# The end of the last batch rebuilt, and x added to the output by adding DMAs

### What does this kernel compute?

```python
def reference(x, Wqkv_w, Wqkv_b, out_w, out_b, router_w, e_bias, W_gate, W_up, W_down, shared_gate, shared_up, shared_down):
    xn = _layernorm(x, axis=-1)                     # x: (8, 512, 512) f32
    # attention, 16 heads of 32
    qkv = (xn @ Wqkv_w.T + Wqkv_b).reshape(b, s, 3, H, HD)
    q, k, v = (qkv[:, :, 0], qkv[:, :, 1], qkv[:, :, 2])
    attn = softmax(einsum('bthd,bshd->bhts', q, k) / sqrt(HD))
    ctx = einsum('bhts,bshd->bthd', attn, v).reshape(b, s, d)
    s = ctx @ out_w.T + out_b
    # routed experts (32, 4 of them a token) and a shared expert
    g = _silu(_L0_ffn_ref(xn, router_w, e_bias, W_gate, W_up, W_down, shared_gate, shared_up, shared_down))
    return x + s * g
```

### What was edited?

In batches 1 to 7, GpSimd no longer adds x to the finished output in slots 1 and 3 of j = 1 and j = 2, and x is no longer loaded for it. In slot 4 of these two groups GpSimd issues a DMA that adds two tiles of x (512 KB) from DRAM onto the output in place, and SyncE's store at j = 2 waits for both. For the last batch the output has four PSUM banks of its own (the two of mx, the two aux), 512 columns wide. The parts of the context that are ready are multiplied in slots 2 to 7 of the last group, and only the last quarter after it. The gate's Silu on ScalarE comes behind the last context instead of ahead of it, all four tiles of x are loaded behind the last group, and the output is stored in four DMAs, one a tile.

```diff
@@ -1035,11 +1035,16 @@
     att_done = sem("c_att_done")
     y_done = sem("c_y_done")
     y_stored = sem("c_y_stored")
+    x_added = sem("c_x_added")
+    last_done = sem("c_last_done")
+    last_gated = sem("c_last_gated")
 
     x_v = x.rearrange("(b t p) d -> b p t d", p=P, t=TT)
     acc_v, acc2_v = (rows[0:T, :].rearrange("(b t p) d -> b p t d", p=P, t=TT) for rows in acc_rows)
     out_v = out.rearrange("(b t p) d -> b p t d", p=P, t=TT)
 
+    last_out = [mx[:, 0, :], mx[:, 1, :], aux[0][:], aux[1][:]]
+
     def rows(h, part):
 
         part = 2 - part if h % 2 else part
@@ -1049,8 +1054,11 @@
 
 
     BANK = {"x0": 0, "max1": 0, "x1": 1, "x2": 0, "q": 1, "max0": 1, "k": 0, "x3": 1}
-    TAIL = tuple(f"t{n}" for n in range(2 * TT))
-    BANK.update({use: (n + 1) % 2 for n, use in enumerate(TAIL)})
+    TAIL = ("t0", "t1")
+    BANK.update({"t0": 1, "t1": 0})
+
+    LAST_OUT = {2: ((0, (0, 1)),), 3: ((1, (0, 1)),), 4: ((2, (0, 1)),), 5: ((3, (0, 1)),),
+                6: ((0, (2,)), (1, (2,))), 7: ((2, (2,)), (3, (2,)))}
     PROLOGUE = (0, 1, 0, 1, 0, 1, 0, 1, 0, 1)
     SLOT_OF_X = {0: 0, 1: 1, 2: 2, 7: 3}
 
@@ -1213,10 +1221,10 @@
                              .rearrange("o h (t s) -> o (h t) s", s=P), part[pair][:].bitcast(F32)
                              ).then_inc(neg_stacked[pair], 16)
 
-        def load_x(b, tt):
+        def load_x(tt):
             if tt >= 2:
-                sp.wait_ge(y_done, TT * b + tt - 1)
-            sp.dma_start(xin[tt % 2][:], x_v[b, :, tt]).then_inc(xin_loaded[tt % 2], 16)
+                sp.wait_ge(y_done, tt - 1)
+            sp.dma_start(xin[tt % 2][:], x_v[B - 1, :, tt]).then_inc(xin_loaded[tt % 2], 16)
 
         for pair in range(2):
             stack_up(0, 0, 1, 0, pair)
@@ -1240,20 +1248,13 @@
                 for a in range(2):
                     stack_rows(a, (j + 1) % 2, 1)
             stack_max(1, BANK["max1"], turn(b, j, "max1") + 1, j % 2)
-            if j == 3:
-                for tt in range(2):
-                    load_x(b, tt)
-            if j == 1 and outs:
-                load_x(b - 1, 2)
             if has(b, j, "q"):
                 stack_up(0, BANK["q"], turn(b, j, "q") + 1, j % 2, 0)
             if j == 2 and outs:
-                sp.wait_ge(y_done, TT * b)
+                sp.wait_ge(x_added, 32 * b)
                 sp.dma_start(out_v[b - 1], gate[:]).then_inc(y_stored, 16)
             if has(b, j, "max0"):
                 stack_max(0, BANK["max0"], turn(b, j, "max0") + 1, (j + 1) % 2)
-            if j == 1 and outs:
-                load_x(b - 1, 3)
             if has(b, j, "k"):
                 stack_up(1, BANK["k"], turn(b, j, "k") + 1, j % 2, 0)
             if j == 1:
@@ -1264,11 +1265,12 @@
                                  ).then_inc(x_turned, 16)
 
         over_groups(sp, step)
-        for tt in (2, 3):
-            load_x(B - 1, tt)
-        sp.wait_ge(y_done, TT * B)
-        sp.dma_start(out_v[B - 1], gate[:]).then_inc(y_stored, 16)
-        sp.wait_ge(y_stored, 16 * B)
+        for tt in range(TT):
+            load_x(tt)
+        for tt in range(TT):
+            sp.wait_ge(y_done, tt + 1)
+            sp.dma_start(out_v[B - 1, :, tt], gate[:, tt, :]).then_inc(y_stored, 16)
+        sp.wait_ge(y_stored, 16 * (B - 1 + TT))
         sp.wait_ge(x_turned, 32 * B)
 
     def scalar(act):
@@ -1369,11 +1371,11 @@
                     ctx_high(g - 1, (j - 1) % G)
 
         over_groups(act, step)
-        open_gate(B - 1)
         head_out(UNITS - 2, G * B - 1, 1, 2)
         head_out(UNITS - 1, G * B - 1, 1, 3)
         invert(G * B - 1, 1)
         ctx_high(G * B - 1, G - 1)
+        open_gate(B - 1)
 
     def vector(dve):
         def high_probs(unit, pair):
@@ -1483,9 +1485,13 @@
         head_out(UNITS - 1, G * B - 1, 3)
         normalise(G * B - 1, 1)
         ctx_low_part(G * B - 1, G - 1)
-        for use in TAIL:
-            tt, half = divmod(int(use[1:]), 2)
-            output(B - 1, half, tt, BANK[use], made(B - 1, G - 1, use))
+        for tt, at in enumerate(last_out):
+            dve.wait_ge(last_done, tt + 1)
+            dve.tensor_tensor(at, at, o_bias[:], ALU.add).then_inc(att_done, 1)
+            if tt == 0:
+                dve.wait_ge(gate_done, B)
+            dve.wait_ge(att_done, 2 * TT * (B - 1) + tt + 1)
+            dve.tensor_tensor(gate[:, tt, :], at, gate[:, tt, :], ALU.mult).then_inc(last_gated, 1)
 
     def gpsimd(pool):
         def low_probs(unit, pair):
@@ -1493,27 +1499,28 @@
             pool.tensor_tensor(p_lo[pair][:], probs[pair][:], p_hi[pair][:].bitcast(F32), ALU.subtract
                                ).then_inc(plo_done, 1)
 
-        def result(b, tt, bank, read):
-            pool.wait_ge(aux_read[bank], read)
-            pool.wait_ge(xin_loaded[tt % 2], 16 * (2 * b + tt // 2 + 1))
+        def result(tt):
+            pool.wait_ge(xin_loaded[tt % 2], 16 * (tt // 2 + 1))
             pool.tensor_tensor(gate[:, tt, :], gate[:, tt, :], xin[tt % 2][:], ALU.add).then_inc(y_done, 1)
 
         def step(b, j):
             g = G * b + j
             for s in range(2 * GH):
                 h, pair = divmod(s, 2)
+                if s == 4 and j in (1, 2) and has(b, 1, "x0"):
+                    pool.wait_ge(aux_read[BANK["x2"]], turn(b, j, "x2") + 1)
                 low_probs(GH * g + h, pair)
                 if s == 2 and j == 3:
                     pool.wait_ge(acc_loaded, 16 * (b + 1))
                     pool.dma_start(gate[:], acc2_v[b], accum_op=ALU.add).then_inc(acc_added, 16)
-                if s in (1, 3) and j in (1, 2) and has(b, 1, "x0"):
-                    use = f"x{s - 1}"
-                    result(b - 1, product(j, s - 1)[3], BANK[use], turn(b, j, use) + 1)
+                if s == 4 and j in (1, 2) and has(b, 1, "x0"):
+                    two = slice(2 * (j - 1), 2 * j)
+                    pool.dma_start(gate[:, two, :], x_v[b - 1, :, two], accum_op=ALU.add).then_inc(x_added, 16)
 
         over_groups(pool, step)
         for tt in range(TT):
-            use = TAIL[2 * tt + 1]
-            result(B - 1, tt, BANK[use], turn(B - 1, G - 1, use) + 1)
+            pool.wait_ge(last_gated, tt + 1)
+            result(tt)
 
     def tensor(pe):
         def turn_maxima(g, pair, bank, free):
@@ -1582,6 +1589,12 @@
         v_product(pe, 1, 0, 1, 4)
         pe.wait_ge(ones_set, 4)
         yp_read(pe)
+
+        def last_product(tt, c):
+            for q, (cp, w) in enumerate(((ctx_hi, w_hi), (ctx_lo, w_hi), (ctx_hi, w_lo))):
+                last = pe.matmul(last_out[tt], cp[:, c, tt * P:(tt + 1) * P], w[:, c, 3 * D:4 * D],
+                                 start=(c == 0 and q == 0), stop=(c == G - 1 and q == 2))
+            return last
 
         def step(b, j):
             g = G * b + j
@@ -1616,15 +1629,27 @@
                         if s == 3 and j == 2:
                             pe.wait_ge(x_turned, 32 * (b + 1))
                         turned_product(pe, a, (j + 2) % G, BANK[use], turn(b, j, use), s - 2 * a - 3)
+                if not follows(b, j, 1):
+                    for tt, parts in LAST_OUT.get(s, ()):
+                        if parts[0] == 0:
+                            pe.wait_ge(clo_done, G * b + 2)
+                            if tt < 2:
+                                pe.wait_ge(mx_read, 2 * GH * (g + 1))
+                            else:
+                                pe.wait_ge(aux_read[tt - 2], turn(b, j, TAIL[3 - tt]))
+                        else:
+                            pe.wait_ge(clo_done, G * b + 3)
+                        for c in parts:
+                            last_product(tt, c)
                 if s == 5 and has(b, j, "max0"):
                     turn_maxima(g + 1, 0, BANK["max0"], turn(b, j, "max0"))
 
         over_groups(pe, step)
         for pair in range(NP):
             weigh_values(UNITS - 1, G - 1, GH - 1, pair)
-        for use in TAIL:
-            tt, half = divmod(int(use[1:]), 2)
-            out_product(B - 1, half, tt, BANK[use], turn(B - 1, G - 1, use))
+        pe.wait_ge(clo_done, G * B)
+        for tt in range(TT):
+            last_product(tt, G - 1).then_inc(last_done, 1)
 
     return Programs(sync, gpsimd, scalar, vector, tensor), Programs(None, ahead_gpsimd, ahead_scalar, ahead_vector, ahead_tensor)
```

### Where does the old version spend its time?

How to read it: one execution, slowest core, us unless ns; L and a number is a source line. 1 busy time by engine, 2 the same in 40 slices (tenths; PEclk the granted TensorE clock), 3 DMA queues, 4 the chain that set the end, 5 groups by cost and what they waited for, 6 DMA issues and landing times.

```text
span 1566.0 us, 23435 instructions
## 1 busy us (share of the span) xinstructions
PE 1460.6 (93%) x7572; PEld 1168.3 (75%) x7572; DVE 1028.1 (66%) x1682; ACT 936.5 (60%) x1281; POOL 974.3 (62%) x590
## 2 busy tenths in 40 slices
PE   3999999989989999999999999999999999999975
PEld 2777877768778888766877777777778778777744
DVE  6766666612333222378888878788788887788782
ACT  3433434323444444367877877877778778778773
POOL 1444444463545655277777778688687787777783
PEclk9999999989999999999999999999999999999987
DMA  8345444617999998434636436356337246264442
GB/s 286 112 167 165 166 170 175 254 58 249 296 291 268 244 265 204 78 73 113 131 65 179 92 98 160 70 135 145 71 108 171 51 139 137 58 176 92 89 137 56
DMA packets 106318, 234.61 MB, mean 150 GB/s; under 512 B 19584, under 2 KB 20608, under 8 KB 101904
## 3 DMA queue, kind: packets, MB, share of 16 engines
q1 hardware_dynamic: 87296, 203.29, 44.7%
q0 software_dynamic: 18960, 30.52, 10.5%
HBM read 120.98 MB, written 61.97 MB: 117 GB/s over the span
## 4 chain that ended last, share of the span: by engine, by line
PE 68%; DVE 9%; DMA 7%; issue 7%; ACT 5%; POOL 3%; SPq 0%; POOLq 0%; DVEq 0%; ACTq 0%
PE pv L1555 11%; PE gu L617 11%; PE aux L1154 9%; PE mx L1533 6%; DMA xs<-xn_rows,tokens 6%; PE sc L1544 6%; PE aux L1164 5%; PE tp L647 5%; PE aux L1568 4%; PE yp L921 4%; DVE neg_max L1420 2%; ACT probs L1280 2%; POOL acc_rows L788 2%; DVE p_hi L1383 2%; PE gup L906 2%
## 5 line engine op out<-in xcount | busy, mean ns | idle before, releaser
L1493 POOL TENSOR_TENSOR p_lo<-probs,p_hi 128x1024 fp32r<-128x1024 f32 x256 | 619.4, 2420 | 215.5 <-DVE p_hi L1383 136.9
L1280 ACT ACTIVATE probs<-sc 128x1024 f32<-128x1024 f32 x256 | 262.0, 1024 | 112.2 <-PE sc L1544 107.8
L1420 DVE TENSOR_REDUCE neg_max<-mx 128x2 f32<-128x1024 f32 x256 | 311.1, 1215 | 11.3 <-PE mx L1533 9.4
L1555 PE MATMUL pv<-p_hi,v_cols 128*96 128x512 f32 x512 | 206.1, 403 | 6.8 <-POOL p_lo L1493 6.4
L1555 PE MATMUL pv<-p_lo,v_cols 128*96 128x512 f32 x512 | 204.4, 399 | 0.0
L1383 DVE CAST p_hi<-probs 128x1024 fp32r<-128x1024 f32 x144 | 130.5, 906 | 92.6 <-ACT probs L1280 85.8
L1533 PE MATMUL mx<-k_stack,q_stack 96*128 96x512 f32 x512 | 165.8, 405 | 15.7 <-DVE neg_max L1420 15.0
L1544 PE MATMUL sc<-q_stack,k_stack 98*128 98x512 f32 x512 | 167.9, 409 | 10.0 <-ACT probs L1280 7.7
L788 POOL DMA_INDIRECT acc_rows<-ys,tokens x64 | 93.8, 1466 | 128.0 <-ACT ys L852 108.3
L275 POOL DMA_INDIRECT slot_table<-entry,slot_no x128 | 127.5, 996 | 43.4 <-issue 43.4
L906 PEld LDWEIGHTS gup<-xt,raw_gu 128*128 128x128 f32 x1024 | 144.5, 198 | 5.7 <-issue 2.3
(11 more groups left out here) (180 smaller groups left out, 3104.1 us busy)
## 6 DMA issues: line engine op xcount, KB each, us to landing
raw_gu<-in_W_gate_dram SPq DMA_DIRECT2D x32, 512.0 KB, 4.6
raw_gu<-in_W_up_dram SPq DMA_DIRECT2D x32, 512.0 KB, 6.2
raw_dn<-in_W_down_dram SPq DMA_DIRECT2D x32, 512.0 KB, 8.3
q_stack<-q_hi SPq DMA_DIRECT2D x128, 128.0 KB, 3.2
k_stack<-k_hi SPq DMA_DIRECT2D x128, 128.0 KB, 3.1
xT_hi<-xT SPq DMA_DIRECT2D x9, 1024.0 KB, 5.0
xT_lo<-xT SPq DMA_DIRECT2D x9, 1024.0 KB, 8.9
xin<-in_x_dram SPq DMA_DIRECT2D x8, 1024.0 KB, 8.6
```

Source lines behind the costliest of these rows:

```text
L1280: act.activation(probs[pair][:], sc[:], ACT.Exp, scale=SCALE).then_inc(exp_done, 1)
L1420: dve.tensor_reduce(neg_max[h // 2][:, h % 2, 2 * tp:2 * tp + 2], mx[:], AX.X, ALU.max, negate=True).then_inc(mx_read, 1)
L1493: pool.tensor_tensor(p_lo[pair][:], probs[pair][:], p_hi[pair][:].bitcast(F32), ALU.subtract).then_inc(plo_done, 1)
L1555: last = pe.matmul(pv[h % 2][0:VW, :], v_cols[c // 2][:, 2 * pair + n, (c % 2) * 2 + h // 2, first:first + 3, :] .rearrange("p b d -> p (b ...
```

### How long did it take before?

| what | value |
|---|---|
| time, median of 3 runs | 1567.78 us (1565.78 to 1568.0) |
| profiled execution: time, span | 1567.78 us, 1566.0 us |
| mean granted TensorE clock | 0.979 of full speed |
| PE busy | 1460.6 us (93% of the span) |
| DVE busy | 1028.1 us (66%) |
| ACT busy | 936.5 us (60%) |
| POOL busy | 974.3 us (62%) |
| GpSimd subtractions p_lo (L1493) | 256, 619.4 us, 2420 ns each |
| adding DMA of the expert sums (L1508) | 8, one a batch, 1272 ns each to issue on GpSimd (median) |

### What happened to the run time?

The edit cost 1.7% of the run time.

The changed kernel takes 1593.55 us (median of 4 runs, 1587.6 to 1594.23) against 1566.78 us for the kernel before: 26.8 us longer, a ratio of 1.0166 (95% interval 1.0136 to 1.0196). The profiled spans are 1592.3 and 1566.0 us. It is slower although TensorE has fewer instructions and GpSimd less to do.

What follows compares the result with a forecast made beforehand. The prediction took TensorE as the bottleneck in batches 1 to 7. Stalls of 34 us, less 7 for the additions and 9 for the end, gave +18, less about 3 for catching up: 1583 us, range 1564 to 1602.

Steps and rivals of the forecast that it cites:

- The landing: Second adding DMA of a batch, 512 KB from GpSimd: estimated 7.5 us to landing, between 6.8 (256 KB) and 9.2 (1 MB).
- The wait: TensorE before the next group's first scores, batches 1 to 7: neg_lo late, stall about 4.9 us, seven times, 34 us.
- The clock: TensorE after each stall: a lower granted clock would add to the sum; no size given.
- The credit of 3 us for engines that catch up: Batches 1 to 7: about 3 us taken off because a stalled TensorE lets the other engines catch up.
- The additions off GpSimd: Batches 1 to 7: additions of x slowed VectorE and TensorE a little; removal credited about 1 us a batch, 7 us.
- The end: Last batch: 8 us gained by output matmuls moved into earlier gaps, perhaps 1 us by the gate and smaller stores.

### Why was the prediction right, and where its sum missed?

**The direction and the cause.** The forecast was a slower kernel, 1583 us with a range of 1564 to 1602, because SyncE's store waits for the second adding DMA of a batch, and the negated maxima for the next group's scores stand behind that store in the same program (neg_lo, their low part, goes last). The kernel took 1593.55 us, 1.0166 times the kernel before (1.0136 to 1.0196), and this is the main cause: TensorE's waits for these copies went from 2.3 us to 30.6 us in all, 27.4 us of it before the first scores of the fourth group (j = 3) of seven batches. With the second adding DMA issued one slot earlier, and nothing else moved, the kernel took 1552.64 us and waited 3.4 us in all, and before the first scores of the fourth group the wait was gone in the six middle batches; one slot later, it took 1613.16 us (one run) and waited 52.0 us.

**The landing.** The forecast put the landing of 512 KB at 7.5 us, between the rows for 256 KB (6.8) and 1 MB (9.2) on the same queue; the trace has 7.3 us (6.1 to 7.9). The Trainium skill, page "DMA: Bandwidth & Descriptors", section "Anatomy of one DMA — SWDGE (gpsimd) path", fits the time of a DMA issued from GpSimd as about 2.0 us plus the bytes at 436 GB/s, which gives an estimate of 3.2 us for 512 KB. By that the copies would have been in time, as the waits below are added up: 3.2 + 1.3 + 3.2 us against the 8.0 us after which TensorE wanted them. The measurement decides: an adding DMA takes about twice as long here, and the rows of the kernel before were the better guide.

**The wait, a little too large.** Forecast were 4.9 us a batch, seven times, 34 us; measured are 3.63 to 4.53 us, seven times, 27.4 us. In a middle batch the store left 7.1 us after the issue of the adding DMA (forecast 7.5), neg_lo 1.3 us behind it, and its landing took 3.2 us (forecast 3.5), while TensorE wanted it 8.0 us after the issue (forecast 7.4): 7.1 + 1.3 + 3.2 - 8.0 is the measured 3.66 us, within the rounding.

**The clock, left out of the sum.** This step missed. The forecast said only that a lower clock would add to its sum. It did so in each of the six middle batches: in one, after 3.66 us of waiting, TensorE ran at a granted clock of 0.51, and one slot took 6.08 us instead of the 3.28 us that it takes at full clock when nothing waits. The slots behind the wait lasted 6.02, 6.11, 6.14, 4.84, 5.57 and 6.08 us; less 6 x 3.28 that is 15.1 us, two thirds of the 22.8 us of the six waits themselves. The batch with the shortest slow slot (4.84 us, at a mean clock of 0.67) was also the shortest batch, 114.40 us against 115.1 to 115.95 for the others, at a wait of 3.90 us, no shorter than in most. The Trainium skill, page "TensorE: Matmul & The Clock Gate", section "What's actually happening", says that the array's clock passes through a gate that is set by how busy the engine has been; this trace agrees, with 1.2 GHz behind every one of these waits: the first pair of scores took 1.21 or 1.22 us each time, for 0.63 at full clock. So the price of such a wait was about 3.8 + 2.5 us.

**The credit of 3 us for engines that catch up.** This step missed too. TensorE's waits on the maxima are 8.6 us in the changed kernel and 8.7 us in the one with the earlier adding DMA, where the long wait is absent; and the six middle batches exceed six batches of that kernel by 38.6 us, where waits and slow slots make 37.9 us, so nothing was given back.

**The additions off GpSimd.** Forecast were 1 us a batch, 7 us in all. With the adding DMA early enough a middle batch took 109.03 us against 110.01 before, 1.0 us less: right.

**The end.** Forecast were 9 us (8 for the products moved ahead, 1 for the gate and the smaller stores). With the new end alone the kernel took 1557.12 us, 0.994 of the kernel before (0.9918 to 0.9962), and the stretch behind the last middle batch was 10.8 us shorter: 8.3 us of it from the first product behind the last context to the end of the span (12.8 instead of 21.1 us), the rest ahead of it.

**The sum as measured.** For six batches: waits 22.8, low clock about 15.8 (what is left of the 38.6 us by which they exceed six batches of 109.03 us; the slow slots show 15.1), less 5.9 for the additions, gives 32.7 us. With 0.6 us ahead of them and the end, 6.9 us shorter with the seventh wait in it, that is 26.4 us. The forecast's +15 (34 - 7 - 9 - 3) was low because it priced the waits 7 us too high and took off 3 us that were not there, but priced the clock at nothing. That the time still lay in the range is owed in part to the first of these errors, which made up for some of the last.

**Where moving the wait does not help.** With the store moved behind the copies instead, the kernel took 1573.78 us: the first wait went, but the store then left late, the reload of the gate waited for it, and the next pair of negated maxima, behind that in the same program, came 2.0 to 2.4 us late.

### What carries over to other kernels?

When a small operation becomes a DMA, ask not only what it costs but who waits for its landing and what stands behind that wait in the same engine's program: here 7 us of landing on a path that nobody needed soon held back two 4 KB copies that TensorE needed at once. Give such a DMA its landing time as a lead (one slot of 3.3 us turned a loss of 27 us into a gain of 13, about 9 of which are the rebuilt end's); moving the wait down the program, in the one place tried, moved part of the loss to the next copies behind it. And price a wait of a busy TensorE by the slot that follows it as well as by its own length.

### What did the runs show of the hardware that was not expected?

- After waits of 3.63 to 4.02 us TensorE's granted clock had fallen to its lower level in all six middle batches (0.50 to 0.67 over the slot behind the wait), and the low clock added 1.6 to 2.9 us each time. Shorter waits did it too. With the store moved behind the copies, the waits of the six middle batches were 1.97 to 2.36 us, and the clock fell in five of them (0.50 in the 2.9 us behind a wait of 2.23 us); behind one of 2.02 us it stayed at 1.00. That batch took 111.44 us, the other five 112.8 to 113.5. In the last batch of the kernel with the earlier adding DMA the clock was 0.50 for 5.9 us behind a wait of 1.34 us, ahead of which TensorE had stood idle three times, for 0.24 to 0.52 us.
- A DMA that adds 512 KB from DRAM onto SBUF landed in 6.1 to 7.9 us, and held GpSimd for 1.18 us to issue (median; 1.27 us in the kernel with the earlier one), a little less than one addition of 128x512 in the kernel before (1.28 to 1.75 us, median 1.50).
- The time to landing rose far less than the size of the transfer on that queue: in the kernel before, plain copies of 64 KB and 256 KB from GpSimd landed after 6.7 and 6.8 us, an adding DMA of 1 MB after 9.2 us (medians).
